# A four-layer convolution kernel: preparation, stage ends and the skip term of the scan arranged anew

### Which function is being tuned?

```python
x = x + L0(gn(x))      # two depthwise convolutions (31x31, 5x5) with batch norm
x = x + L1(gn(x))      # 1x1, filter in 8x8 patches by FFT, depthwise 3x3, gelu(x1) * x2, 1x1
x = x + L2(gn(x))      # selective scan
x = x + L3(gn(x))      # depthwise 7x7 with kernels made from the pooled input

# L2, on seq = x as (B, L, C)
proj = seq @ W_proj.T + b_proj
x_in, delta, Bm, Cm = split(proj)                    # 192, 192, 16, 16
delta = softplus(delta + dt_bias); A = -exp(A_log)
def step(h, inp):
    d_t, x_t, b_t, c_t = inp
    h = exp(d_t[..., None] * A) * h + (d_t * x_t)[..., None] * b_t[:, None, :]
    return h, einsum('bdn,bn->bd', h, c_t)
y = scan(step) + x_in * D                            # the skip term
out = y @ W_out.T + b_out
```

### Which lines change?

Preparation: VectorE clears the large tile of taps itself, GpSimd only the small one, and each layer's taps are stored when they are made. Spectral block: VectorE clears `xn`, GpSimd only `ypad`. In the last image GpSimd takes the upper part first and gates it inside the stage; the last projections go in the order of `TAIL`, into two PSUM banks, and the statistics run one chunk behind. Scan stage: VectorE makes a diagonal matrix of D; TensorE adds `dmat` times `u` to the sum of states after slot 8; ScalarE copies y out of PSUM in slot 4, where VectorE formerly added D u; TensorE waits for each bank by itself.

```diff
@@ prepare_kernels
         def _(pool):
-            for name, t, *_ in plan:
-                nc.gpsimd.memset(pad[name][:], 0.0).then_inc(cleared, 1)
+            nc.gpsimd.memset(pad["l3"][:], 0.0).then_inc(cleared, 1)
...
-            dve.wait_ge(cleared, len(plan))
+            chain.step(dve, v.memset(pad["l0"][:], 0.0))
             dve.wait_ge(abs_done, len(loads))
             for name, t, *src in plan:
+                if name == "l3":
+                    dve.wait_ge(cleared, 1)
...
-            sp.wait_ge(chain.sem, chain.n)
             for name, t, *_ in plan:
+                sp.wait_ge(chain.sem, made[name])
@@ spectral_block
+    POOL_END = POOL[8:] + POOL[:8]
+    GELU_END, GATE_END = 10, 10
+    TAIL = [(o, ch) for part in ((0, 1, 2), (3, 4, 5, 6)) for o in range(NHALF) for ch in part]
...
-            nc.gpsimd.memset(xn[:], 0.0).then_inc(zeroed, 1)
...
-                for q, (part, t) in enumerate(POOL):
+                for q, (part, t) in enumerate(POOL if left else POOL_END):
+                    if q == GATE_END and not left:
+                        gate(g, p, 0, True)
...
-            for part in range(PARTS):
-                gate(B - 1, 1, part)
+            gate(B - 1, 1, 1, True)
...
+            def project_last(g, p, k):
+                o, ch = TAIL[k]
+                if (o, ch) in ((0, 0), (0, 3)):
+                    pe.wait_ge(gated, PARTS * g + (2 if ch else 1))
+                pe.wait_ge(added, 2 * NCH * g + max(k + 1, 2))
+                bank = [O, T[1]][k % 2]
+                mm(bank[0:HC, 0:CW], w_out[:, o * HC:(o + 1) * HC], acc[:, p, 0, ch * CW:(ch + 1) * CW], start=True, stop=True).then_inc(o_done, 1)
...
+                    if s == GELU_END and not left:
+                        gelu(g, p, 0)
...
+            v.memset(xn[:], 0.0).then_inc(xn_zeroed, 1)
...
             for k in range(2 * NCH):
-                residual(B - 1, k)
-                statistics(B - 1, k)
+                residual(B - 1, k, True)
+                if k:
+                    statistics(B - 1, k - 1, True)
+            statistics(B - 1, 2 * NCH - 1, True)
@@ scan_block
+        dmat = sb("d_diagonal", [128, ND, 128])
...
+            def add_skip(i, j):
+                pe.wait_ge(p_kept, at(i, j, PREP, PREP))
+                for k in range(ND):
+                    mm(Yb[k][:, 0:TS], dmat[:, k, :], u[:, j % 2, k, :], start=False, stop=False)
+
             def add_state(i, j, n):
                 pe.wait_ge(hc_done, at(i, j, NST, n + RING + 1))
-                if n == 0:
-                    pe.wait_ge(ys_done, at(i, j + 1, ND))
                 for k in range(ND):
+                    if n == 0:
+                        pe.wait_ge(ys_done, at(i, j, ND, k + 1))
                     last = mm(Yb[k][:, 0:TS], ident[:], hc[:, n % RING, k, :], start=(n == 0), stop=(n == NST - 1))
...
                         add_state(i, *divmod(j * NST + n - BACKLOG, NST))
+                        if n == 8:
+                            add_skip(i, j)
...
+            def finish_y(i, j):                                   # ScalarE
+                act.wait_ge(y_done, at(i, j + 1, NST, RING))
+                act.wait_ge(out_done, at(i, j + 2, ND))
+                for k in range(ND):
+                    a_(ys[:, k, :], Yb[k][:, 0:TS], ACT.Copy).then_inc(ys_done, 1)
...
                             keep_state(i, *divmod(j * NST + n - 1, NST))
+                        if n == BACKLOG:
+                            finish_y(i, j - 1)
...
-            def finish_y(i, j):                                   # VectorE
-                dve.wait_ge(y_done, at(i, j + 1, NST, RING))
-                for k in range(ND):
-                    v.scalar_tensor_tensor(ys[:, k, :], u[:, j % 2, k, :], vec[:, k, 3:4], Yb[k][:, 0:TS], ALU.mult, ALU.add).then_inc(ys_done, 1)
...
+            for k in range(ND):
+                v.tensor_scalar(dmat[:, k, :], ident[:], vec[:, k, 3:4], None, ALU.mult).then_inc(ready, 1)
...
-                        if n == BACKLOG:
-                            finish_y(i, j - 1)
                         scan(i, j, n)
```

More of the change, by code:

```diff
@@ L194, in prepare_kernels @@
         cleared = sem("pads_cleared")
-        chain = Chain(sem("kernels_chain"), 24)
+        chain, made = Chain(sem("kernels_chain"), 25), {}
         stored = sem("kernels_stored")
@@ L241, in _ @@
                     chain.step(dve, v.tensor_copy(mxr[name][:, :, :, j], mx[name, j][:].unsqueeze(2).to_broadcast([HC, NHALF, B])))
+                made[name] = chain.n
             chain.per = chain.n
@@ L817, in spectral_block @@
         A = [bank("psum_a0"), bank("psum_a1")]
-        consts, zeroed = sem("consts"), sem("zeroed")
+        consts, zeroed, xn_zeroed = sem("consts"), sem("zeroed"), sem("xn_zeroed")
         gain_ps, gain_done = sem("gain_psum"), sem("gain")
@@ L891, in load_res, with store @@
                     sp.dma_start(xres[:, o, :], of(x1b, g)[:, o, :]).then_inc(res_in[o], 16)
-            def store(g):
+            def store(g, tail=False):
                 for o in range(NHALF):
-                    sp.wait_ge(added, 2 * NCH * g + (o + 1) * NCH + 2)
+                    sp.wait_ge(added, 2 * NCH * g + (TAIL.index((o, NCH - 1)) + 1 if tail else (o + 1) * NCH) + 2)
                     met()
@@ L917, in _ @@
             store_mv(B - 2, 0)
-            store(B - 1)
+            store(B - 1, True)
             store_mv(B - 1, 1)
@@ L930, in _, with gate @@
             nc.gpsimd.memset(ypad[:], 0.0).then_inc(zeroed, 1)
-            nc.gpsimd.memset(xn[:], 0.0).then_inc(zeroed, 1)
             pool.sem_inc(taps_pool, 2)
-            def gate(g, p, part):
+            def gate(g, p, part, tail=False):
                 pool.wait_ge(gelu_done, PARTS * g + part + 1)
-                pool.wait_ge(taps_pool, NP * (g + 1) + 2 if part == 0 else NP * (g + 1) - NP // 2 + 2)
+                pool.wait_ge(taps_pool, NP * (g + 1) + 2 if part == tail else NP * (g + 1) - NP // 2 + 2)
                 x = slice(part * PX // PARTS, (part + 1) * PX // PARTS)
@@ L1014, in _ @@
             for k in range(2 * NCH):
-                project(B - 1, 1, k)
+                project_last(B - 1, 1, k)
             pe.wait_ge(mv_moved, 16 * B + 48)
@@ L1026, in _ @@
             a_(gain[:], T[0][:, 0:C], ACT.Copy).then_inc(gain_done, 1)
-            act.wait_ge(zeroed, 2)
+            act.wait_ge(xn_zeroed, 1)
             def normalise(g, a, behind):
@@ L1062, in first_tap, with product @@
                 a_(acc_part(p, h, part), seen(h, p, part, 0), ACT.Copy, scale=w_dw[:, h, 0:1]).then_inc(tap0, 1)
-            def product(g, p, q):
-                part, t = POOL[q]
+            def product(g, p, q, order):
+                part, t = order[q]
                 act.wait_ge(taps_pool, NP * g + q + 1)
@@ L1081, in stage @@
                     if s in TAP0:
-                        first_tap(g, p, 1, PARTS - 1 - TAP0.index(s))
+                        first_tap(g, p, 1, PARTS - 1 - TAP0.index(s) if left else TAP0.index(s))
                     if s in GELU and done:
@@ L1085, in stage @@
                     if s in POOL_AT:
-                        product(g, p, POOL_AT.index(s))
+                        product(g, p, POOL_AT.index(s), POOL if left else POOL_END)
+                    if s == GELU_END and not left:
+                        gelu(g, p, 0)
                     if left >= 2 and s % (NS // PA) == 1 and s > 1:
@@ L1091, in _ @@
                 normalise(0, a, False)
+            act.wait_ge(zeroed, 1)
             for s in range(NS + BEHIND):
@@ L1096, in _ @@
             turns(act, B, stage)
-            for part in range(PARTS):
-                gelu(B - 1, 1, part)
+            gelu(B - 1, 1, 1)
             norm.act_root(act, 0)
@@ L1126, in tap, with residual @@
                     v.scalar_tensor_tensor(to, unit(0, p, u, t), w_dw[:, 0, t:t + 1], y, ALU.mult, ALU.add).then_inc(taps, 1)
-            def residual(g, k):
-                o, ch = divmod(k, NCH)
+            def residual(g, k, tail=False):
+                o, ch = TAIL[k] if tail else divmod(k, NCH)
                 if ch == 0:
@@ L1133, in residual, with statistics @@
                 x = xres[:, o, ch * CW:(ch + 1) * CW]
-                v.tensor_tensor(x, x, O[0:HC, 0:CW], ALU.add).then_inc(added, 1)
-            def statistics(g, k):
-                o, ch = divmod(k, NCH)
+                bank = T[1] if tail and k % 2 else O
+                v.tensor_tensor(x, x, bank[0:HC, 0:CW], ALU.add).then_inc(added, 1)
+            def statistics(g, k, tail=False):
+                o, ch = TAIL[k] if tail else divmod(k, NCH)
                 dve.wait_ge(added, 2 * NCH * g + k + 3)
@@ L1404, in _ @@
             sp.sem_inc(stat_stored, 32)
-            sp.wait_ge(ready, 12)
+            sp.wait_ge(ready, 15)
             load_gn(0)
@@ L1496, in _ @@
             pe.sem_inc(y_done, RING - BACKLOG)
-            pe.wait_ge(ready, 12)
+            pe.wait_ge(ready, 15)
```

(9 more changed lines are left out.)

### Where does the old version spend its time?

The page is one execution under the profiler, slowest core; times in us unless marked ns, Lnnn a source line. Parts: engine busy times, 40 slices in busy tenths (PEclk is TensorE's granted clock), DMA queues, the critical chain, the costliest instruction groups (busy, mean ns, idle before and its releaser), DMA issues. The chain is left out here.

```text
span 9075.9 us, 125715 instructions
## 1 busy us (share of the span) xinstructions
PE 7850.2 (86%) x35705; PEld 4747.4 (52%) x35705; DVE 6761.0 (74%) x8478; ACT 4378.2 (48%) x9386; POOL 5327.5 (59%) x2575
## 2 busy tenths in 40 slices
PE   6999999999677775888888888888888888869999
PEld 4666666666566552444444444444444444435555
DVE  3555555555488886899999999999999999953333
ACT  1222222222577773666666666666666666632221
POOL 0000000000488886788888888888887887866665
PEclk9999999999899996999999999999999999989999
DMA  5666566665233332233333333333333333336665
GB/s 140 148 150 157 144 150 150 154 148 140 66 102 96 96 102 80 79 94 85 86 92 88 84 88 92 86 86 94 85 84 95 87 84 94 85 97 158 163 162 147
DMA packets 371441, 1001.89 MB, mean 110 GB/s; under 512 B 84909, under 2 KB 238469, under 8 KB 348165
## 3 DMA queue, kind: packets, MB, share of 16 engines
q1 hardware_dynamic: 333574, 823.55, 35.8%
q10 hardware_dynamic: 31519, 131.36, 5.5%
q0 software_dynamic: 5632, 38.62, 1.8%
HBM read 819.89 MB, written 209.30 MB: 113 GB/s over the span
## 5 line engine op out<-in xcount | busy, mean ns | idle before, releaser
L1684 POOL TENSOR_TENSOR l_hc<-l_h,l_crep 128x1176 f32<-128x1176 f32 x1024 | 2534.0, 2478 | 796.8 <-DVE l_h L1723 481.4
L1492 PE MATMUL l_psum_y<-l_hc,l_ident 128*128 128x392 f32 x6168 | 2278.6, 515 | 85.8 <-DVE l_y L1734 83.5
L446 PE MATMUL l_psum_conv<-l_hi,l_toep 112*128 112x432 f16 (+8 forms) x7680 | 1997.2, 328 | 4.7 <-issue 3.6
L1492 PEld LDWEIGHTS l_psum_y<-l_hc,l_ident 128*128 128x128 f32 x6168 | 1214.1, 200 | 976.3 <-issue 128.2
L1723 DVE TENSOR_TENSOR_SCAN l_h<-l_decay,l_psum_dub 128x1179 f32<-128x1179 f32 x576 | 1502.8, 2609 | 53.5
L1588 ACT ACTIVATE l_decay<-l_delta,l_aneg 128x392 f32<-128x392 f32 x2313 | 1310.1, 610 | 1.2 <-POOL l_delta L1640 0.5
L446 PE MATMUL l_psum_conv<-l_lo,l_toep 112*128 112x432 f16 (+8 forms) x3840 | 1259.6, 328 | 0.0
L402 POOL DMA_DIRECT2D l_x<-in_x x32 | 16.5, 516 | 1978.9 <-DVEq L661 1924.5
L1707 DVE TENSOR_TENSOR l_psum_dub<-l_du,l_psum_b 128x1179 f32<-128x1179 f32 x768 | 1067.0, 1389 | 79.4 <-ACT l_du L1575 45.7
L951 POOL TENSOR_TENSOR l_acc<-l_acc,l_prod 96x1568 f32<-96x1568 f32 x256 | 900.1, 3518 | 198.3 <-ACT l_prod L1067 184.4
L446 PEld LDWEIGHTS l_psum_conv<-l_hi,l_toep 112*128 112x128 f16 x7680 | 760.2, 99 | 469.1 <-issue 8.4
(11 more groups left out here) (246 smaller groups left out, 12779.6 us busy)
## 6 DMA issues: line engine op xcount, KB each, us to landing
l_toep<-taps_l SPq DMA_DIRECT2D x384, 645.8 KB
l_crep<-bc_seq SPq DMA_DIRECT2D x1028, 196.0 KB, 3.6
l_toep<-copies SPq DMA_DIRECT2D x384, 154.0 KB
l_brep<-bc_seq SPq DMA_DIRECT2D x514, 98.0 KB, 3.1
l_x<-x ACTq DMA_DIRECT2D x33, 1344.0 KB, 14.4
x<-l_xo SPq DMA_DIRECT2D x130, 336.0 KB, 4.1
out_dram<-l_out ACTq DMA_DIRECT2D x32, 1260.0 KB, 7.7
l_x<-x SPq DMA_DIRECT2D x132, 294.0 KB, 7.6
```

Source lines behind the costliest of these rows:

```text
L446: last = mm(CV[j][:, i0 * B:(i0 + n) * B], rows_[:, r * PITCH:r * PITCH + OUT], img[:, p, i0 + d:i0 + d + n, c * B:(c + 1) * B], start=(d ...
L1492: last = mm(Yb[k][:, 0:TS], ident[:], hc[:, n % RING, k, :], start=(n == 0), stop=(n == NST - 1))
L1684: nc.gpsimd.tensor_tensor(hc[:, n % RING], h[:, n % 4, :, 1:TE], crep[:, q % CRING, n % CN, :].unsqueeze(1).to_broadcast([128, ND, TS]), A ...
```

### How long did it take before?

| | before |
|---|---|
| median time (9085.08 to 9086.38) | 9085.39 us |
| the profiled execution: its time, its span | 9077.63 us, 9075.9 us |
| TensorE busy | 7850.2 us, 86% |
| VectorE busy | 6761.0 us, 74% |
| ScalarE busy | 4378.2 us, 48% |
| GpSimd busy | 5327.5 us, 59% |

### What was expected?

The prediction took VectorE to bound the scan stage, busy 957.33 of 1,000 us. From 9085 us it took 100 for the scan and 27 for the seams, 8958 us; it predicted 8955 us, 8 times in 10 between 8905 and 9010.

### Did it help?

Run time went down by 1.6%.

| | before | after |
|---|---|---|
| median time | 9085.24 us | 8940.17 us (8936.62 to 8944.49) |
| ratio to before | | 0.9841, 95% interval 0.9824 to 0.9858 |
| span of the profiled execution | 9075.9 us | 8934.6 us |
| TensorE busy | 7850.2 us | 7902.3 us |
| VectorE busy | 6761.0 us | 6667.8 us |

The account below looks back on a forecast made before the run.

Parts of the forecast that it names:

- VectorE's queue: Scan: taking the three L1734 instructions, 1.69 us, out of each of 64 steps takes 102 us from the path.
- The relief of TensorE: Scan: TensorE no longer waits 1.34 us for L1734; copies per bank may give back some VectorE idle time; no figure.
- ScalarE's burst: Scan: ScalarE's burst around the softplus grows; taken, with slot 8's lost slack, to cancel TensorE's relief; no figure.
- TensorE's lost slack in slot 8: Scan, slot 8: TensorE loses its slack; taken, with ScalarE's burst, to cancel TensorE's relief; no figure.
- The products: Scan: three more TensorE products per step, 2.14 us, take it from 57.7 to about 59.8 us, under VectorE's 63.8.
- The fear that they would land ahead of the spread of B in full: Scan: all 2.06 us of added products per step show, 132 us, nothing gained from L1734: 9190 us; slower 0.04.
- the three copies: Scan: ScalarE gets three copies of about 0.59 us per step and has the room.
- The seams: Start, last projections and other seams, with the diagonal's 0.6 us cost: together about -27 us.
- The start: Kernel start: VectorE clears one tile itself and stores it earlier instead of standing 15.55 us behind GpSimd; about 9 us.
- the end of the spectral block: The 14 last projections, 36 us in lockstep: two banks and six moved ahead of the last gate give about 16 us.

Follow-up runs that it names:

- the seams alone: The kernel before with only the changed preparation, spectral block and stage ends and starts, the scan stage being the old one: 9052.73 us, ratio 0.9968.

### Why the prediction held in its time and missed in its reasons

8955 us was foretold and 8940 us measured. That the time came so close was in part luck: one term had the wrong cause, one was set off to nothing, and one was missing, and their errors partly cancelled.

**VectorE's queue was not the main source.** The prediction said that VectorE is the bound of the scan, at 957 of 1,000 us busy, so that taking 1.69 us of work from it in each of 64 steps takes 102 us from the time. That step failed: VectorE is not the only bound. With three instructions of the same size put back on VectorE, on which nobody waits, the kernel took 8967 us, 27 us more and not 102; the scan took 4291.7 us instead of 4261.0. What these instructions had done before was to stand ahead of TensorE's next sum. The main cause of the measured gain is that this sum starts earlier in each step: 1.76 us behind VectorE's product for slot 4 (the drive, delta u times B) instead of 3.14. With the sum alone held back to 2.84 us, and VectorE's queue as short as the change makes it, the kernel took 9051 us: 111 of the scan's 125 us were gone. From the sum the chain runs over TensorE's projections of u and ScalarE's copy of them to ScalarE's decays, for which VectorE stands in slot 7 (1.39 us before, 1.05 us after the change); with the sum held it also runs over the spread of B to the drive of slot 6 (1.33 us).

The four scan times show how the two parts hang together (from the first to the last decay, in us):

| | sum starts late | sum starts early |
|---|---|---|
| VectorE has the work of y | 4386.0 (before) | 4291.7 (work put back) |
| VectorE is free of it | 4372.2 (sum held) | 4261.0 (changed kernel) |

The earlier sum is worth 94 us with VectorE's work in place and 111 us without it. Freeing VectorE is worth 31 us once the sum starts early. Where it starts late, the table shows 14 us, but the two kernels of that column are not equally late: on the mean over the steps the sum starts 3.12 us behind the drive in the kernel before and 2.85 us in the one with the sum held. By our estimate that difference alone, 64 times 0.27 us, is 17 us, so freeing VectorE there may be worth nothing. A busy share of 96% did not mean that each microsecond of work counts. Of the 43 us of idle time in 1,000, VectorE stood 20.8 us for ScalarE's decays, where the chain over TensorE was the longer one, and work taken out ahead of such a wait only makes the wait longer. With the work put back and the sum early, 2.6 us of this wait were left.

**The relief of TensorE was seen and thrown away.** The prediction noted that TensorE waited 1.34 us for y and then took 5.88 us for 12 passes, and set this off against ScalarE's burst and TensorE's lost slack in slot 8, without a figure for either. It was the larger part. In one typical step, from VectorE's drive of slot 4 to that of slot 8, the start came 1.38 us earlier and the passes took 5.41 us, together 1.85 us, which is the whole shortening of this cycle from 18.41 to 16.56 us and, to 0.1 us, that of the step.

The 12 passes belong to the clock. The granted clock over just these passes, in the windows of before, of the changed kernel and of the one with the sum held (the third number from the end):

```profile
5045.76:5051.64 5.88, 5.88 (x13) 3.23 (x14) 5.74 (x3) 5.36 (x8) 3.35 (x2) 0.71 0.41 120
```

```profile
5041.92:5047.33 5.41, 5.41 (x14) 2.96 (x14) 5.27 (x3) 5.35 (x6) 3.68 (x3) 0.76 0.41 128
```

```profile
5010.77:5017.21 6.44, 6.44 (x13) 3.54 (x14) 5.27 (x3) 5.55 (x8) 5.01 (x3) 0.65 0.35 109
```

Each is a mean of two levels: the granted clock is 0.50 (1.2 GHz) in the first part of the passes and 1.00 (2.4 GHz) in the rest. At 1.00 throughout, 12 such passes take 4.12 us; at 0.71, 0.76 and 0.65 that would be 5.8, 5.4 and 6.3 us, and measured were 5.88, 5.41 and 6.44. The Trainium skill, in "TensorE: Matmul & The Clock Gate", section "What's actually happening", tells that an idle array is throttled to 1.2 GHz and that activity releases it to 2.4 GHz. The three traces agree with it: ahead of the passes TensorE did nothing but a spread of B for 4.98, 3.39 and 4.48 us (in the order of the rows), the clock fell to the lower level in that time, and it rose again while they ran. They do not show that a longer wait makes the passes slower: TensorE stood longest before the change (5.0 us with one spread of 0.34 us in it), and the slowest passes, 6.44 us, came with the sum held, behind 4.5 us with one spread of 0.51 us. What sets the moment at which the clock falls is open here.

**The products were rightly taken as free.** The prediction let TensorE take 2.14 us more per step without cost. Without them the scan took 4267.4 us, no less than with them. Made twice they cost 41.7 us of scan, where they add 2.14 us to each of 64 steps, so the slack ends within the second set. The fear that they would land ahead of the spread of B in full, 132 us (137 us by the 2.14 us that six passes take), did not come true. Other slips of the prediction's working are too small to matter: a step is 68.5 and not 68.4 us, and the three copies take 1.27 us together and not three times 0.59 us.

**The seams were sized nearly right.** Foretold were 27 us, and the seams alone gave 29 us by the medians (0.9968, 0.9957 to 0.9979). The start gave 10.4 us (9 foretold), and the end of the spectral block 19.3 us (16 foretold): the last eight products follow each other, the granted clock is 0.53 over their first 5.8 us and 1.00 behind, and the chain of 14 round trips at 1.78 and 0.87 us is gone. The seam between the first convolution and the spectral block gave 0.3 us: with the clearing of `xn` off GpSimd, ScalarE waited for the norm's values from memory instead (10.93 us, against 11.14 us for the clearing before).

**The last stage was left out.** Its 14.6 us of loss stand in no line of the diff, and the prediction has no term for them. With 96 idle increments ahead of its code on TensorE's queue it fell from 1017.3 to 1006.4 us, although they delay its start by 4.7 us, and the kernel to 8925 us; the place of TensorE's code is the likely cause. The loss offset 14.6 of the 25 us that the scan gave beyond the 100 us foretold, which is the other reason why the sum looked so good: -125 and +14.6 against -100, and -30 against -27.

### What carries over to other kernels?

An instruction on the busiest engine can cost more by whom it keeps waiting than by its own length: before pricing its removal by its duration, follow what the engine that waits for it does next, down to the next wait of the busiest engine. To tell the two apart, put back a twin on which nobody waits, and hold back the waiter without the twin, to the moment at which it started before; two runs give the whole table. And compare the untouched stages of two traces as well, since a sum that comes out right can hide a gain and a loss.

### What was not expected of the hardware?

A later loop of TensorE, in a stage that the change does not touch, became slower: four stalls of 1.3 to 2.3 us for which the profile shows neither an engine nor a transfer (7.9 us in all), three of them with a stretch of lower granted clock behind (0.71, 0.67 and 0.50 over the next 5 us), and 14.6 us more in a stage of 1003. With 96 more instructions ahead of the stage's loop, one such stall of 0.7 us was left in it. The length of the stage goes with these stalls in all eight kernels, but which distance or boundary matters, and whether it is the fetch of the code, was not tried.
